# Last stage: sums on TensorE, normalising on ScalarE, statistics two groups ahead

### What does this kernel compute?

```python
def _moe(x, wg, w1, b1, w2, b2):
    ...
    mask1 = jax.nn.one_hot(idx, E, dtype=x.dtype)
    loc = jnp.sum((jnp.cumsum(mask1, 0) - 1.0) * mask1, -1).astype(jnp.int32)
    keep = loc < cap
    ...
    out = jnp.where(keep[:, None], gate_val[:, None] * y[jnp.minimum(slot, E * cap - 1)], 0.0)
    return out.reshape(L, N, D)
y1 = _ln(x + _mha(x, in_proj_w, in_proj_b, out_proj_w, out_proj_b), ln1_g, ln1_b)
y2 = _ln(y1 + _moe(y1, wg, w1, b1, w2, b2), ln2_g, ln2_b)
return y2
# the caller, with x3 the layer's input:
x = x3 + y2
```

### Which lines change?

`keep` times the experts' rows, plus y1, is made by TensorE in PSUM (`mix`): a matmul of the identity with y1's 512 columns, then one matmul per tile with a diagonal matrix that holds `keep`, which ScalarE writes (`diag`). A second PSUM tile (`base`, two buffers) takes the residual through the identity and the offset through `first`, a matrix with a single row of ones. VectorE's `moments` reads `mix` for the statistics, and also writes the negated mean; GpSimd makes the power and their product; ScalarE writes the normalised rows `nn`. VectorE's `finish` multiplies by the weight and adds `base`. `moments` is issued two groups ahead of `finish`, four groups are loaded ahead, and the loads of a group wait for its `mix` and `base`.

```diff
@@ -2512,8 +2512,10 @@
         def sb(name, shape):
             return ctx.enter_context(nc.sbuf_tensor("f_" + name, shape, F32))
         sem = semaphores(nc, ctx, "f")
+        ident = sb("ident", [P, P])
         before = sb("before", [P, P])
         ones = sb("ones", [P, P])
+        first = sb("first", [P, P])
         mhalf = sb("mhalf", [P, NC])
         lg = sb("lg", [P, D])
         lb = sb("lb", [P, D])
@@ -2523,16 +2525,22 @@
         earlier = sb("earlier", [P, NE, NT + 1])
         loc = sb("loc", [P, NE, NT])
         keep = sb("keep", [P, NT])
-        BUFS = 3
+        BUFS, MIXES, BASES = 4, 3, 2
         xt = sb("xt", [P, BUFS, NC, D])
         yt = sb("yt", [P, BUFS, NC, D])
         mo = sb("mo", [P, BUFS, NC, D])
+        diag = sb("diag", [P, 2, NC, P])
+        nn = sb("nn", [P, 2, NC, D])
         xo = sb("xo", [P, 2, NC, D])
         st = sb("st", [P, NC, 6])
-        mv = sb("mv", [P, 2, NC, 2])
-        ve = sb("ve", [P, 2, NC])
-        rstd = sb("rstd", [P, 2, NC])
+        mv = sb("mv", [P, NC, 2])
+        ve = sb("ve", [P, MIXES, NC])
+        nm = sb("nm", [P, MIXES, NC])
+        rstd = sb("rstd", [P, MIXES, NC])
+        shift = sb("shift", [P, MIXES, NC])
         counted = [ctx.enter_context(nc.psum_tensor(f"f_counted{n}", [P, NE, NT], F32)) for n in range(2)]
+        mix = ctx.enter_context(nc.psum_tensor("f_mix", [P, MIXES, NC * D], F32))
+        base = ctx.enter_context(nc.psum_tensor("f_base", [P, BASES, NC * D], F32))
         block = ctx.enter_context(nc.Block())
 
         @block.sync
@@ -2540,49 +2548,109 @@
             sp.dma_start(rts[:, :, :], route.rearrange("(i p) e -> p i e", p=P)).then_inc(sem("route"), 16)
 
             def load(s):
-                for to, of in ((mo, moe_in), (yt, y_in), (xt, x_in)):
-                    sp.dma_start(to[:, s % BUFS, :, :], load_seq(of, s)).then_inc(sem(f"loaded{s % BUFS}"), 16)
+                n = s % BUFS
+                for to, of in ((mo, moe_in), (yt, y_in)):
+                    sp.dma_start(to[:, n, :, :], load_seq(of, s)).then_inc(sem(f"loaded{n}"), 16)
+                sp.dma_start(xt[:, n, :, :], load_seq(x_in, s)).then_inc(sem(f"x_loaded{n}"), 16)
 
             load(0)
             sp.dma_start(lg[:, :], ln_g.partition_broadcast(P)).then_inc(sem("weights"), 16)
             sp.dma_start(lb[:, :], ln_b.partition_broadcast(P)).then_inc(sem("weights"), 16)
-            load(1)
-            load(2)
+            for s in range(1, BUFS):
+                load(s)
             for s in range(NSEQ):
+                if s + BUFS < NSEQ:
+                    sp.wait_ge(sem("mixed"), s + 1)
+                    sp.wait_ge(sem("based"), s + 1)
+                    load(s + BUFS)
                 sp.wait_ge(sem("x_used"), s + 1)
                 sp.dma_start(load_seq(x_out, s), xo[:, s % 2, :, :]).then_inc(sem(f"stored{s % 2}"), 16)
-                if s + BUFS < NSEQ:
-                    load(s + BUFS)
             for a in range(2):
                 sp.wait_ge(sem(f"stored{a}"), 16 * (NSEQ // 2))
 
         @block.gpsimd
         def _(pool):
+            make_identity(pool, ident, sem("ident"))
             link, _ = chain(pool, sem("setup"), 0)
             pool.memset(mhalf[:, :], -0.5)
             pool.memset(ones[:, :], 1.0)
             link(pool.memset(before[:, :], 1.0))
+            link(pool.memset(first[:, :], 1.0))
             pool.affine_select(out=before[:, :], in_=before[:, :], compare_op=ALU.is_gt, fill=0.0, base=0,
                                pattern=[[1, P]], channel_multiplier=-1).then_inc(sem("masks"), 1)
+            pool.affine_select(out=first[:, :], in_=first[:, :], compare_op=ALU.is_ge, fill=0.0, base=0,
+                               pattern=[[0, P]], channel_multiplier=-1).then_inc(sem("masks"), 1)
             for s in range(NSEQ):
+                n = s % MIXES
                 pool.wait_ge(sem("var_ready"), s + 1)
-                pool.tensor_tensor(rstd[:, s % 2, :], ve[:, s % 2, :], mhalf[:, :], ALU.pow).then_inc(sem("rstd_ready"), 1)
+                if s >= MIXES:
+                    pool.wait_ge(sem("normed"), s - MIXES + 1)
+                pool.tensor_tensor(rstd[:, n, :], ve[:, n, :], mhalf[:, :], ALU.pow).then_inc(sem("rstd_ready"), 1)
+                pool.wait_ge(sem("rstd_ready"), s + 1)
+                pool.tensor_tensor(shift[:, n, :], nm[:, n, :], rstd[:, n, :], ALU.mult).then_inc(sem("shift_ready"), 1)
+
+        @block.scalar
+        def _(act):
+            act.wait_ge(sem("ident"), 2)
+            act.wait_ge(sem("kept"), 1)
+
+            def diagonal(s):
+                if s >= 2:
+                    act.wait_ge(sem("mixed"), s - 1)
+                for c in range(NC):
+                    last = act.activation(diag[:, s % 2, c, :], ident[:, :], ACT.Identity,
+                                          scale=keep[:, s * NC + c:s * NC + c + 1])
+                last.then_inc(sem("diag_ready"), 1)
+
+            def normalise(s):
+                n = s % MIXES
+                act.wait_ge(sem("shift_ready"), s + 1)
+                if s >= 2:
+                    act.wait_ge(sem("x_used"), s - 1)
+                for c in range(NC):
+                    last = act.activation(nn[:, s % 2, c, :], mix[:, n, c * D:(c + 1) * D], ACT.Identity,
+                                          scale=rstd[:, n, c:c + 1], bias=shift[:, n, c:c + 1])
+                last.then_inc(sem("normed"), 1)
+
+            diagonal(0)
+            diagonal(1)
+            for s in range(NSEQ):
+                if s + 2 < NSEQ:
+                    diagonal(s + 2)
+                normalise(s)
 
         @block.tensor
         def _(pe):
-            pe.wait_ge(sem("masks"), 1)
+            pe.wait_ge(sem("ident"), 2)
+            pe.wait_ge(sem("masks"), 2)
             pe.wait_ge(sem("hot_ready"), 1)
             flat = hot[:, :, :].rearrange("p e i -> p (e i)")
             pe.matmul(counted[1][:, :, :].rearrange("p e i -> p (e i)"), ones[:, :], flat, start=True, stop=True)
             pe.matmul(counted[0][:, :, :].rearrange("p e i -> p (e i)"), before[:, :], flat, start=True, stop=True)\
               .then_inc(sem("counted"), 1)
+            pe.wait_ge(sem("weights"), 32)
+            for s in range(NSEQ):
+                n = s % BUFS
+                if s >= MIXES:
+                    pe.wait_ge(sem("normed"), s - MIXES + 1)
+                pe.wait_ge(sem(f"loaded{n}"), 32 * (s // BUFS + 1))
+                pe.matmul(mix[:, s % MIXES, :], ident[:, :], yt[:, n, :, :].rearrange("p c d -> p (c d)"), start=True, stop=False,
+                          skip_group_check=True)
+                pe.wait_ge(sem("diag_ready"), s + 1)
+                for c in range(NC):
+                    last = pe.matmul(mix[:, s % MIXES, c * D:(c + 1) * D], diag[:, s % 2, c, :], mo[:, n, c, :],
+                                     start=False, stop=True, skip_group_check=True)
+                last.then_inc(sem("mixed"), 1)
+                if s >= BASES:
+                    pe.wait_ge(sem("x_used"), s - BASES + 1)
+                pe.wait_ge(sem(f"x_loaded{n}"), 16 * (s // BUFS + 1))
+                pe.matmul(base[:, s % BASES, :], ident[:, :], xt[:, n, :, :].rearrange("p c d -> p (c d)"), start=True, stop=False)
+                pe.matmul(base[:, s % BASES, :], first[:, :], lb[:, :].unsqueeze(1).to_broadcast([P, NC, D]),
+                          start=False, stop=True).then_inc(sem("based"), 1)
 
         @block.vector
         def _(dve):
             link, _ = chain(dve, sem("dve"), 0)
-
-            def row(t):
-                return t[:, :].unsqueeze(1).to_broadcast([P, NC, D])
 
             dve.memset(total[:, :, :], 1.0)
             link(dve.memset(earlier[:, :, 0:1], 0.0))
@@ -2596,43 +2664,40 @@
             link(dve.tensor_tensor(loc[:, :, :], earlier[:, :, 0:NT], counted[0][:, :, :], ALU.add))
             link(dve.tensor_scalar(loc[:, :, :], loc[:, :, :], float(CAP), None, ALU.is_lt))
             link(dve.tensor_tensor(loc[:, :, :], loc[:, :, :], hot[:, :, :], ALU.mult))
-            link(dve.tensor_reduce(keep[:, :], loc[:, :, :].rearrange("p e i -> p i e"), AX_X, ALU.add))
-
-            def gather(s):
-                n = s % BUFS
-                dve.wait_ge(sem(f"loaded{n}"), 48 * (s // BUFS + 1))
+            dve.tensor_reduce(keep[:, :], loc[:, :, :].rearrange("p e i -> p i e"), AX_X, ALU.add).then_inc(sem("kept"), 1)
+
+            def moments(s):
+                n = s % MIXES
+                dve.wait_ge(sem("mixed"), s + 1)
                 for c in range(NC):
-                    last = dve.scalar_tensor_tensor(out=mo[:, n, c, :], in0=mo[:, n, c, :], scalar=keep[:, s * NC + c:s * NC + c + 1],
-                                                    in1=yt[:, n, c, :], op0=ALU.mult, op1=ALU.add)
-                link(last)
-                for c in range(NC):
-                    last = dve.bn_stats(st[:, c, :], mo[:, n, c, :])
```

(32 more changed lines are left out.)

### Where does the old version spend its time?

One profiled execution on the slowest core, in us unless ns is written; L12 is line 12 of the kernel. 1 busy time (PEld: TensorE's weight loads), 2 busy tenths in 40 slices (PEclk: granted clock), 3 DMA queues, 4 the chain that ended last, 5 costly groups with the idle time before them and its releaser, 6 DMA issues. The chain is left out here.

```text
span 4153.9 us, 156173 instructions
## 1 busy us (share of the span) xinstructions
PE 3444.7 (83%) x66741; PEld 2420.7 (58%) x66741; DVE 2957.8 (71%) x5649; ACT 1928.1 (46%) x3735; POOL 1728.7 (42%) x2578
## 2 busy tenths in 40 slices
PE   5888888864599999999999999999999985888860
PEld 3555555534366666676676667766766664555530
DVE  4777666635677787787787777777887652788749
ACT  1322222214455555555555555555555432677640
POOL 1333333321255655555656555655555551000001
PEclk8999999985799999999999999999999996999965
DMA  0222222229322222222222222222222221011115
GB/s 28 50 52 52 52 52 52 50 56 106 81 52 51 54 56 47 51 54 56 52 52 56 53 49 52 54 52 55 53 54 54 44 39 57 22 31 26 26 27 154
DMA packets 687681, 219.62 MB, mean 53 GB/s; under 512 B 529744, under 2 KB 660760, under 8 KB 686616
## 3 DMA queue, kind: packets, MB, share of 16 engines
q1 hardware_dynamic: 687000, 209.64, 25.7%
HBM read 155.16 MB, written 54.29 MB: 50 GB/s over the span
## 5 line engine op out<-in xcount | busy, mean ns | idle before, releaser
L1592 PE MATMUL d_pa<-d_wv,d_hs 128*128 128x512 f32 x1024 | 521.6, 645 | 5.2 <-issue 2.8
L1821 DVE SCALAR_TENSOR_TENSOR d_acc<-d_pa,d_cq,d_acc 128x512 f32<-128x512 f32 x576 | 431.2, 749 | 48.4 <-ACT d_acc L1407 32.8
L1384 POOL TENSOR_TENSOR d_prod<-d_ablk,d_tblk 128x15 f32<-128x15 f32 (+7 forms) x960 | 346.0, 360 | 220.7 <-DMA d_ablk<-a_blocks 148.0
L1388 POOL TENSOR_TENSOR d_tblk<-d_tblk,d_prod 128x28 f32<-128x28 f32 (+7 forms) x896 | 350.3, 391 | 70.2
L1374 POOL TENSOR_TENSOR d_f<-d_ms,d_mhalf 128x16 f32<-128x16 f32 x64 | 240.1, 3752 | 328.5 <-DVE d_ms L1875 328.5
L1369 POOL TENSOR_TENSOR d_dd<-d_dd,d_allowed 128x1024 f32<-128x1024 f32 x64 | 151.2, 2363 | 357.9 <-DVE d_dd L1854 357.9
L1592 PEld LDWEIGHTS d_pa<-d_wv,d_hs 128*128 128x128 f32 x1024 | 190.9, 201 | 186.6 <-issue 177.1
L1407 ACT ACTIVATE d_acc<-d_pa,d_cq 128x512 f32<-128x512 f32 x192 | 131.9, 687 | 330.6 <-PE d_pa L1567 328.5
L266 POOL TENSOR_TENSOR a_act<-a_act,a_cws 128x512 f32<-128x512 f32 x128 | 160.4, 1266 | 275.5 <-DMA a_cws<-cw_rows 159.3
L1567 PE MATMUL d_pa<-d_hq,d_wqk 128*128 128x259 f32 x768 | 224.8, 416 | 56.2 <-DVE d_acc L1821 29.9
L1821 DVE SCALAR_TENSOR_TENSOR d_acc<-d_pc,d_cq,d_acc 128x512 f32<-128x512 f32 x192 | 144.1, 751 | 100.2 <-ACT d_acc L1407 95.6
(11 more groups left out here) (385 smaller groups left out, 8606.7 us busy)
## 6 DMA issues: line engine op xcount, KB each, us to landing
a_cws<-cw_rows SPq DMA_DIRECT2D x32, 1024.0 KB, 10.2
d_dd<-running SPq DMA_DIRECT2D x128, 256.0 KB, 4.3
d_hs<-h_t SPq DMA_DIRECT2D x512, 32.0 KB, 2.5
t_blocks<-d_tblk SPq DMA_DIRECT2D x128, 128.0 KB, 1.7
a_blocks<-d_at SPq DMA_DIRECT2D x512, 16.0 KB, 1.8
d_ablk<-a_blocks SPq DMA_DIRECT2D x64, 128.0 KB
d_tt<-t_blocks SPq DMA_DIRECT2D x512, 16.0 KB
d_ti<-t_blocks SPq DMA_DIRECT2D x384, 16.0 KB, 1.9
```

Of the source, the lines that this page charges most:

```text
L1384: link(pool.tensor_tensor(prod[:, 0:n, 0:s + 1], ablk[:, s, s + 1:SB].unsqueeze(2).to_broadcast([P, n, s + 1]), tblk[:, 0, s, 0:s + 1].uns ...
L1388: link(pool.tensor_tensor(tblk[:, 0, s + 1:SB, 0:s + 1], tblk[:, 0, s + 1:SB, 0:s + 1], prod[:, 0:n, 0:s + 1], ALU.subtract))
L1592: last = pe.matmul(pa[:, B + m, :], hs[:, u % 2, t, :], wv[:, t, cols(m)], start=(t == 0), stop=(t == TAPS - 1))
L1821: last = dve.scalar_tensor_tensor(out=own, in0=raw(p, u, e)[:, :, t:t + QT], scalar=cq[:, t, col:col + 1], in1=own, op0=ALU.mult, op1=ALU.add)
```

### How long did it take before?

| | us |
|---|---|
| median of 3 runs | 4158.87 |
| lowest and highest | 4154.79, 4166.24 |
| the profiled execution: its time, its span | 4156.53, 4153.9 |
| the last phase: first instruction, first gather, end of the span | 4040.2, 4055.84, 4153.9 |

### What did the forecast say?

VectorE was taken as the bound before, TensorE and VectorE in turn after. Thirteen periods +61 us, end -6, filling +8: +63, less a few for stretches at the higher clock, +58; so 4,217 us, range 4,178 to 4,240.

### Faster or slower?

The edit hardly moved the run time (+0.35%).

The changed kernel takes 4175.52 us (median of 6 runs, 4163.89 to 4181.18) against 4158.2 us before (6 runs, 4154.79 to 4166.24): a ratio of 1.0035, 95% interval 1.0018 to 1.0052, so some 15 to 17 us slower. The forecast was 4,217 us with a range from 4,178: the direction holds, the size does not.

What follows compares the result with a forecast made beforehand.

Steps and rivals of the forecast that it cites:

- the direction: Sign of the whole forecast: the changed kernel gets slower, chance 0.92; faster 0.04, within 0.3% 0.04.
- VectorE bound the phase before: Last phase before the change: VectorE is the bound, busy 37.64 of 40 us, 5.88 us a group.
- The loop, TensorE's whole group plus VectorE's in every period: Last phase, two base buffers: TensorE works only while VectorE waits; 7.2 + 3.2 + 0.2 = 10.6 us a period.
- I expect mostly the low clock: TensorE in the last phase: idle 3 us each period, so mostly 1.2 GHz, its group 7.2 us against 3.6 at 2.4.
- The term of 61 us: Last phase: thirteen periods of 10.6 us against 5.88 add about 61 us.
- The case of the high clock: Last phase at the high clock throughout: a period of about 7.0 us, and the time about 4,178 us.
- The filling of the first groups: Start of the last phase: filling the first three groups at ScalarE and TensorE adds about 8 us.
- the two short finishes at the end: End of the last phase: two short finishes give back some 6 us.

### Why the direction was right and the size wrong

**Main cause.** The changed kernel is slower (4175.52 against 4158.2 us) because the two-groups-ahead statistics and the residual's PSUM tile with two buffers make TensorE and VectorE take turns: the tile's next buffer comes free with the same finish after which VectorE wants the next sum, and that sum stands behind the tile in TensorE's order. A group takes 3.77 us on TensorE plus 3.06 on VectorE, 6.83 us, where VectorE alone took 5.88; 4 of the 13 steady periods took 8.3 to 8.6 at a lower clock. With the statistics put back to one group ahead, and nothing else altered, a group took 3.47 us and the kernel 0.9932 of the time before (0.9907 to 0.9957).

**VectorE bound the phase before: right.** It was busy 37.64 of 40 us, and the change cut its part to 3.06 us a group, forecast as 3.2.

**The loop, TensorE's whole group plus VectorE's in every period: right.** A third buffer for the residual's tile, or the next group's sum issued ahead of the residual's on TensorE, opened it and gave 3.47 us for most groups, at 0.9931 and 0.9934 of the time before. That kernels that keep the same four-engine chain and the same transfers run at half the period excludes both as the cause. In the traces the next sum never started before the waiting residual's matmul, and altering that order alone halved the period. The Trainium skill, "TensorE: Matmul & The Clock Gate", section "Step-by-step: what each phase is for", says that matmuls stay in program order and only weight loads are pulled ahead; the traces agree.

**"I expect mostly the low clock": this step failed.** The prediction put 13 periods at 10.6 us, at 1.2 GHz, because a late stretch of the kernel before with TensorE busy 4.44 of 8 us had stayed at a granted clock of 0.50. In the changed kernel the granted clock was 0.93 over the steady stretch. For 47.8 us of it the clock was 1.00 with TensorE busy 26.13 us and waiting 3.10 us in every period. Two more profiles of it showed 7 and 9 of 13 periods under 7 us. The term of 61 us came out at 18.2: the 13 periods, nine of about 6.85 us and four of about 8.4, took 95.3 us together, against 77.1 in the profile before.

How long a period wholly at the low clock would be, 10.6 us by the prediction, was not measured on the changed kernel: none of the 39 periods in three profiles was longer than 8.7 us. The nearest case is the version with the offset moved to VectorE, which has one matmul fewer and one pass more. There a period with its whole burst at the low clock took 9.31 us, where the prediction's terms give 10.6 - 1.75 (the matmul) + 0.7 (the pass) = 9.55. So that price was about right, and the share of such periods was the error.

**The case of the high clock, 7.0 us a period and about 4,178 us, was nearly what happened.** Its sum is off: by the prediction's own terms, 13 x (7.0 - 5.88) + 8 - 6 = 16.6 us, it comes to 4,175 us, and the range that began at this case began 3 us too high. That 4,175 is the time measured is in part chance: the real period is 0.17 us shorter than 7.0, and four long periods add 6.5 us that this case does not have.

**Why the clock could not be read off the busy share.** TensorE was busy 4.44 of 8 us in a stretch before and 26.13 of 47.8 after, nearly the same share, at granted clocks of 0.50 and 1.00. The changed kernel also lies near the border between the two, since small edits move it to either side. With the offset's matmul left out TensorE did about 2.6 us of high-clock work a period in place of 3.5 and waited the same 3.10 us; the granted clock fell to 0.71 and the periods rose to 7.5 to 8.7 us. With three matmuls whose result nobody reads put into the wait, every period was 6.83 us or barely more. The stretch that the prediction went by had another pattern (2.04 us bursts, 1.32 us waits) and was no guide. Within bursts the clock rose (2.07, then 1.02 us for matmuls of the same size), and more matmuls made the loop faster. The Trainium skill, the same page, section "What's actually happening", says "the default state is throttled, and activity releases the throttle"; the traces agree. What exactly decides near the border stays open here.

**The other terms: right.** The filling of the first groups was forecast at +8 us and the two short finishes at the end at -6. By the traces the last pass of the first finish began 29.6 us after the phase's start, against 23.6 before, so the filling cost 6.0; the last two finishes followed after 1.33 and 2.32 us, against 5.88 and 3.20, so the end gave back 5.4. With the 18.2 us of the 13 periods this makes the 18.8 us by which the phase got longer.

### What carries over to other kernels?

When work is issued ahead on one engine and its inputs are made by another, write down for each wait which group of the other engine it needs: if the buffer's wait and the look-ahead name the same group, the engines alternate and their times add up. One more buffer, one group less of look-ahead, or another issue order opened it here; all three gave 3.47 us for most groups in place of 6.83. And price both clock levels in such a loop, because taking a matmul away made it longer here (7.5 to 8.7 us in place of mostly 6.83).

### What was not expected of the hardware?

Leaving out 0.86 us of matmul a group lengthened the period from 6.83 us (most of them) to 7.5 to 8.7, as the granted clock fell from 0.93 to 0.71; with VectorE adding the offset, four matmuls a group whose result nobody reads shortened the period from between 8.2 and 9.3 us to 6.70. With the statistics one group ahead the transfers moved 304 GB/s over the 30 us in which loads and stores both ran, and 321 over 28 us with the residual on GpSimd and six groups loaded ahead; means over longer stretches are lower (271 and 259), because in part of them no loads ran. At the higher rates the 1 MB of a group takes 3.3 to 3.5 us, close to the periods of 3.2 and 3.47. The kernel before, which VectorE held to 5.88 us a group, moved 138 GB/s. The time ahead of the phase varied by 33 us between profiles of kernels with the same earlier phases, more than the effect of the change (18.8 us), so each reading above rests on the phase's own trace beside the measured ratio.

```profile
4075.00:4105.00 30.00, 30.00 (x125) 17.73 (x124) 24.24 (x104) 22.95 (x70) 14.06 (x18) 1.00 1.08 304
```

```profile
4090.00:4118.00 28.00, 17.87 (x90) 11.67 (x88) 26.11 (x108) 23.46 (x72) 25.00 (x28) 1.00 1.15 321
```

The rows are the two stretches at 304 and 321 GB/s. Their DMA shares, the column ahead of the rate, exceed 1, so this column is no measure of how full the transfers are.
